# Projections and V of an attention block in float32r parts, with another order of the first loads

**Profiler page.** How to read it: one execution, slowest core, us unless ns; L and a number is a source line. 1 busy time by engine, 2 the same in 40 slices (tenths; PEclk the granted TensorE clock), 3 DMA queues, 4 the chain that set the end, 5 groups by cost and what they waited for, 6 DMA issues and landing times.

```text
span 2496.8 us, 51679 instructions
## 1 busy us (share of the span) xinstructions
PE 2316.9 (93%) x19216; PEld 1386.2 (56%) x19216; DVE 2052.5 (82%) x3101; ACT 1720.9 (69%) x2423; POOL 527.2 (21%) x490
## 2 busy tenths in 40 slices
PE   5999999999999999999999998652999999999992
PEld 2333333333333333333333333542999999999992
DVE  5788888888889889889889990772898899988995
ACT  0177777777777777777777777223878888788871
POOL 1021021021021020120120004573222222222222
PEclk6599999999999999999999999665999999999996
DMA  8022022032031031130130200246445554555325
GB/s 252 1 73 65 2 76 62 1 84 54 1 90 48 6 103 31 30 95 14 40 98 2 69 1 6 86 141 200 122 121 140 171 128 122 138 132 164 60 49 150
DMA packets 123896, 201.36 MB, mean 81 GB/s; under 512 B 20064, under 2 KB 79840, under 8 KB 117600
## 3 DMA queue, kind: packets, MB, share of 16 engines
q1 hardware_dynamic: 100064, 167.35, 22.8%
q0 software_dynamic: 21888, 28.72, 6.1%
q10 hardware_dynamic: 1792, 3.15, 0.5%
HBM read 191.33 MB, written 74.42 MB: 106 GB/s over the span
## 4 chain that ended last, share of the span: by engine, by line
PE 88%; POOL 3%; DVE 3%; issue 2%; ACT 2%; DMA 2%; SPq 0%; POOLq 0%; ACTq 0%; DVEq 0%
PE bank L650 23%; PE wide L630 17%; PE bank L780 14%; PE wide L799 14%; PE wide L615 13%; POOL slots L563 3%; PE bank L678 3%; PE bank L687 2%; PE wide L765 1%; ACT probs L869 1%; PE bank L669 1%; DVE mpart L976 1%; DMA probs<-probs 1%; DVE stat L1239 0%; DVE v_all L1227 0%
## 5 line engine op out<-in xcount | busy, mean ns | idle before, releaser
L976 DVE TENSOR_REDUCE mpart<-wide 128x2 f32<-128x1024 f32 x1024 | 1246.9, 1225 | 189.7 <-PE wide L615 175.9
L869 ACT ACTIVATE probs<-wide 128x1024 f32<-128x1024 f32 x1024 | 1048.2, 1024 | 341.7 <-PE wide L630 337.5
L650 PE MATMUL bank<-probs,vw 128*20 128x256 f32 x8192 | 644.4, 386 | 4.7 <-ACT part L860 0.6
L630 PE MATMUL wide<-kq 50*128 50x512 f32 x2048 | 513.3, 498 | 0.8 <-DVE mpart L976 0.8
L615 PE MATMUL wide<-kq 48*128 48x512 f32 x2048 | 469.8, 456 | 23.3 <-DMA kq<-halves 19.4
L630 PEld LDWEIGHTS wide<-kq 50*128 50x128 f32 x2048 | 191.0, 183 | 408.2 <-issue 272.8
L799 PE MATMUL wide<-x_r,w_r 128*128 128x256 f32 x2880 | 401.8, 286 | 6.6 <-DVE w_r L1131 5.1
L780 PE MATMUL bank<-w_r,h_r 128*128 128x256 f32 x2880 | 384.3, 283 | 1.1 <-DVE free L1179 1.1
L799 PEld LDWEIGHTS wide<-x_r,w_r 128*128 128x128 f32 x2880 | 369.1, 193 | 7.3 <-issue 5.2
L780 PEld LDWEIGHTS bank<-w_r,h_r 128*128 128x128 f32 x2880 | 362.6, 192 | 1.3 <-DVE free L1179 1.3
L929 ACT ACTIVATE free<-wide,bup_sb 128x256 f32<-128x256 f32 x480 | 246.6, 514 | 131.6 <-PE wide L799 129.6
(11 more groups left out here) (143 smaller groups left out, 1314.6 us busy)
## 6 DMA issues: line engine op xcount, KB each, us to landing
v_all<-w_exp SPq DMA_DIRECT2D x120, 1024.0 KB
halves<-hl SPq DMA_DIRECT2D x64, 512.0 KB, 3.8
kq<-halves SPq DMA_DIRECT2D x112, 192.0 KB, 4.1
free<-slots SPq DMA_DIRECT2D x60, 264.0 KB, 3.2
bdn_sb<-b_exp SPq DMA_DIRECT2D x60, 128.0 KB, 2.1
swapped<-plain SPq DMA_DIRECT2D x56, 128.0 KB, 2.3
v_all<-x_t SPq DMA_DIRECT2D x8, 512.0 KB, 9.0
v_all<-x SPq DMA_DIRECT2D x4, 1024.0 KB, 10.3
```

Source lines behind the costliest of these rows:

```text
L630: last = nc.tensor.matmul(dst[:, e * QC:(e + 1) * QC], kq[rows, g % 2, 1, kt // NQ, pr, kt % NQ * P:(kt % NQ + 1) * P], kq[rows, g % 2, 0, ...
L650: last = nc.tensor.matmul(banks[6][32 * h:32 * h + VW, cols], vw[:, g % 2, kt, h, :], probs[:, step % 2, h, cols], start=(kt == 0 and half ...
L869: nc.scalar.activation(probs[:, step % 2, 2 * pr:2 * pr + 2, :], wide[PLACE["P2", slot] % 3][:, :].rearrange("p (e c) -> p e c", e=2), ACT ...
L976: nc.vector.tensor_reduce(mpart[:, bn % 2, :, pr, t, kc], wide[PLACE["P1", n] % 3][:, :].rearrange("p (e c) -> p e c", e=2), X, ALU.max).t ...
```

**Timings so far.**

- time, median of 3 runs: 2500.63 us (2499.86 to 2501.21)
- the profiled execution's own time: 2498.58 us
- its span: 2496.8 us
- TensorE matmul busy: 2316.9 us (93%)
- VectorE busy: 2052.5 us (82%)
- ScalarE busy: 1720.9 us (69%)
- GpSimd busy: 527.2 us (21%)
- chain that ended last: TensorE 88% of the span
- projections A (L678), busy: 78.3 us
- V (L687), busy: 61.4 us

**Computes.**

```python
q, k, v = x @ wq.T + bq, x @ wk.T + bk, x @ wv.T + bv   # x: (2, 2048, 256), 16 heads of 16
q = q * cos + rotate_half(q) * sin                      # and k the same
scores = einsum('bhqd,bhkd->bhqk', q, k) / sqrt(16)
out = einsum('bhqk,bhkd->bhqd', softmax(scores), v)
x = layernorm(x + out @ wo.T + bo)
```

**Change tried.** x and the weights of the projections are loaded as float32 into space that the second operand slot uses later, and split in a high part (ScalarE) and a low part (GpSimd), both float32r. A and V jobs then make three products, high x high, high x low, low x high. A is three items of two 512-column products, in place of four items of one 256-column float32 product; V stays at four items, of three products each. The first group's projections stay float32; chunk 0 is projected a second time with the rows of the weights swapped, in place of the swap by DMA. Four V jobs stand in slots ahead of the first maximum scores, the next four in the slots after, and the second batch's eight in one group. The second batch's x is loaded, and split on GpSimd, during the group before that. Chunks 2 and 3 of the head are rotated between the first reductions on VectorE, and SyncE issues their reads. `hl` has two buffers instead of four.

```diff
-    hl = sb("hl", [P, CPB, 2, QC], f32r)
+    hl = sb("hl", [P, 2, 2, QC], f32r)
+    wqk_r = sb("wqk_r", [P, GPB, 2, DC, P], f32r)
+    xr = nc.alloc_sbuf_tensor_at("xr", [P, CPB, 2, DC, QC], f32r, offset=v_at)
+    wv_r = sb("wv_r", [P, 2, DC, D], f32r)
...
-        for i in range(4):
-            put(SLOTS * (n // CPB) + (8, 20, 40, 52)[n % CPB] + i, ("A", n, i, i == 3))
-    V_AT = [-LEAD + 4 * k for k in range(8)] + [SLOTS * (k // 3) + (72, 80, 104)[k % 3] for k in range(8)]
+        for i in range(3):
+            put(SLOTS * (n // CPB) + (8, 20, 40, 52)[n % CPB] + i, ("A", n, i, i == 2))
+    HEAD = LEAD + 16
+    V_AT = [-HEAD + 4 * k for k in range(8)] + [SLOTS * (GPB - 1) + k for k in (12, 16, 28, 32, 44, 48, 57, 61)]
...
+    for c in range(CPB):
+        SP_AT.setdefault(SLOTS * (GPB - 2) + (68, 79, 90, 110)[c], []).append(("X", c))
+        POOL_AT.setdefault(SLOTS * (GPB - 2) + (71, 82, 93, 113)[c], []).append(("X", c))
...
# SyncE
-            swap_first(0)
-            for c in range(CPB):
-                if c + 1 < CPB:
-                    swap_first(c + 1)
+            sp.wait_ge(s_fhl, 1)
+            write_halves(0, 0)
+            for c in range(1, CPB):
+                swap_first(c)
+            for c in range(1, CPB):
                 sp.wait_ge(s_fhl, c + 1)
                 write_halves(0, c)
+                if c >= 2:
+                    sp.wait_ge(s_hld[c % 2], 64)
+                    read_halves(sp, 0, c)
...
# GpSimd, ahead of its slots
+            for c in range(CPB):
+                pool.wait_ge(s_xhi, c + 1)
+                nc.gpsimd.tensor_tensor(xr[:, c, 1], x_raw[:, c], xr[:, c, 0].bitcast(f32), ALU.subtract).then_inc(s_xlo, 1)
+                if c == 0:
+                    pool.wait_ge(s_whi, 1)
+                    nc.gpsimd.tensor_tensor(wv_r[:, 1], wv_raw[:, :, :], wv_r[:, 0].bitcast(f32), ALU.subtract).then_inc(s_wlo, 1)
...
# TensorE
+            project_first(0, wqk_raw[:, 0], 0)
+            pe.wait_ge(s_wsw, 16)
+            project_first(0, wsw_raw, 4)
...
-                    last = nc.tensor.matmul(banks[7][:, cols], wqk_sb[:, g % GPB, dc], xt_sb[:, chunk, dc, cols],
-                                            start=(dc == 0), stop=(dc == DC - 1))
+                    for dc, (a, b) in ORDER[2 * i:2 * i + 2]:
+                        last = nc.tensor.matmul(banks[7], wqk_r[:, g % GPB, a, dc], xr[:, c, b, dc],
+                                                start=(dc + a + b == 0), stop=(dc == DC - 1 and a == 1))
...
-                    last = nc.tensor.matmul(banks[7][:, tile % 2 * D:(tile % 2 + 1) * D], xt_sb[:, chunk, dc, t * P:(t + 1) * P],
-                                            wv_sb[:, dc], start=(dc == 0), stop=(dc == DC - 1))
+                    for a, b in PAIRS:
+                        last = nc.tensor.matmul(banks[7][:, tile % 2 * D:(tile % 2 + 1) * D], xr[:, c, a, dc, t * P:(t + 1) * P],
+                                                wv_r[:, b, dc], start=(dc + a + b == 0), stop=(dc == DC - 1 and a == 1))
...
-            for slot in range(-LEAD, ALL):
+            for slot in range(-HEAD, ALL):
                 if slot >= 0:
                     scores(slot)
-                if slot + LEAD < ALL:
+                if 0 <= slot + LEAD < ALL:
                     max_scores(slot + LEAD)
...
# ScalarE
+            x_high(0)
...
+            act.wait_ge(s_wv, 16)
+            nc.scalar.activation(wv_r[:, 0], wv_raw[:, :, :], ACT.Copy).then_inc(s_whi, 1)
+            x_high(1)
+            store_first(1)
+            x_high(2)
+            store_first(2)
+            x_high(3)
+            store_first(3)
+            for c in range(2):
+                act.wait_ge(s_hld[c % 2], 32 * (c // 2 + 1))
...
                 read_halves(act, 0, c)
+                if c == 0:
...
+                    nc.scalar.activation(wqk_r[:, :, 0], wqk_raw[:, :, :, :], ACT.Copy).then_inc(s_whi, 1)
...
-            for slot in range(-LEAD, ALL):
+            for slot in range(-HEAD, ALL):
...
# VectorE
+            rotate_first(0)
+            rotate_first(1)
...
                     reduce_scores(slot + LEAD)
+                if slot + LEAD in (3, 7):
+                    rotate_first(2 + (slot + LEAD) // 4)
```

More of the change, by code:

```diff
@@ L61, with program @@
 EPS = 1e-5
-def program(nc, x, x_t, w_qk, w_v, w_o, b_qk, b_v, b_o, rope, w_gate, w_exp, b_exp, out):
+def program(nc, x, x_t, w_qk, w_sw, w_v, w_o, b_qk, b_v, b_o, rope, w_gate, w_exp, b_exp, out):
     def sb(name, shape, dt=f32):
@@ L78, in program @@
     rope_sb = sb("rope_sb", [P, CPB, 2, QC])
-    hl = sb("hl", [P, CPB, 2, QC], f32r)
+    hl = sb("hl", [P, 2, 2, QC], f32r)
+    wqk_r = sb("wqk_r", [P, GPB, 2, DC, P], f32r)
+    v_at = -(-nc.sbuf_base // 32) * 32
     v_all = sb("v_all", [P, NG, TPB, GW])
@@ L83, in program @@
     identf, identb = sb("identf", [P, P]), sb("identb", [P, P], bf16)
[L86 to L89, removed]
+    xr = nc.alloc_sbuf_tensor_at("xr", [P, CPB, 2, DC, QC], f32r, offset=v_at)
+    x_raw = nc.alloc_sbuf_tensor_at("x_raw", [P, CPB, DC, QC], f32, offset=kq_at + 4 * 4 * S)
+    wqk_raw = nc.alloc_sbuf_tensor_at("wqk_raw", [P, GPB, DC, P], f32, offset=kq_at + 6 * 4 * S)
+    wv_raw = nc.alloc_sbuf_tensor_at("wv_raw", [P, DC, D], f32, offset=kq_at + 6 * 4 * S + 4 * GPB * DC * P)
+    wsw_raw = nc.alloc_sbuf_tensor_at("wsw_raw", [P, DC, P], f32, offset=kq_at + 6 * 4 * S + 4 * (GPB * DC * P + DC * D))
+    wv_r = sb("wv_r", [P, 2, DC, D], f32r)
+    bqk_sb = sb("bqk_sb", [P, GPB + 1])
     bv_sb = sb("bv_sb", [P, D])
+    stage_at = -(-nc.sbuf_base // 32) * 32
     plain, swapped = sb("plain", [P, QC]), sb("swapped", [P, QC])
+    stage = nc.alloc_sbuf_tensor_at("stage", [P, DC, QC], f32, offset=stage_at)
     vw = sb("vw", [P, 2, TPB, HPG, VW])
@@ L171, in program @@
     banks += [nc.alloc_psum_tensor(f"bank{i}", [P, QC], f32)[:, :] for i in range(6, 8)]
+    s_wall, s_wsw = sem("wqk_rest_loaded"), sem("wsw_loaded")
+    s_whi, s_wlo = sem("weights_high"), sem("weights_low")
+    s_xhi, s_xlo = sem("x_high"), sem("x_low")
+    s_next, s_nexthi, s_nextlo = sem("next_x_loaded"), sem("next_x_high"), sem("next_x_low")
     s_wqk, s_bqk, s_wv, s_bv, s_bo_ld = sem("wqk_loaded"), sem("bqk_loaded"), sem("wv_loaded"), sem("bv_loaded"), sem("bo_loaded")
-    s_xt = [sem(f"xt_loaded_{i}") for i in range(NC)]
+    s_xt = [sem(f"xt_loaded_{i}") for i in range(CPB)]
     s_rope = [sem(f"rope_loaded_{i}") for i in range(CPB)]
@@ L184, in program @@
     s_chain, s_hl = sem("rope_step"), sem("halves_made")
-    s_hld = [sem(f"halves_written_{c}") for c in range(CPB)]
+    s_hld = [sem(f"halves_written_{c}") for c in range(2)]
     s_kqd = [[sem(f"operand_{slot}_{c}") for c in range(CPB)] for slot in range(2)]
@@ L294, in program @@
     PAIRS = ((0, 0), (0, 1), (1, 0))
+    ORDER = [(dc, pair) for dc in range(DC) for pair in PAIRS]
     DOWN_LAG = 4
@@ L308, in _ @@
         def _(sp):
-            sp.dma_start(wqk_sb[:, 0], w_qk[:, 0]).then_inc(s_wqk, 16)
+            sp.dma_start(wqk_raw[:, 0], w_qk[:, 0]).then_inc(s_wqk, 16)
+            sp.dma_start(x_raw[:, 0], x_t[0]).then_inc(s_xt[0], 16)
+            sp.dma_start(wsw_raw[:, :, :], w_sw).then_inc(s_wsw, 16)
             sp.dma_start(bqk_sb[:, :], b_qk).then_inc(s_bqk, 16)
-            for c in range(CPB):
-                sp.dma_start(xt_sb[:, c], x_t[c]).then_inc(s_xt[c], 16)
+            sp.dma_start(rope_sb[:, 0], rope[0]).then_inc(s_rope[0], 16)
+            for c in range(1, CPB):
+                sp.dma_start(x_raw[:, c], x_t[c]).then_inc(s_xt[c], 16)
+            sp.dma_start(wv_raw[:, :, :], w_v).then_inc(s_wv, 16)
+            for c in range(1, CPB):
                 sp.dma_start(rope_sb[:, c], rope[c]).then_inc(s_rope[c], 16)
-            sp.dma_start(wv_sb[:], w_v).then_inc(s_wv, 16)
+            sp.dma_start(wqk_raw[:, 1:GPB], w_qk[:, 1:GPB]).then_inc(s_wall, 16)
             def write_halves(g, c):
-                sp.dma_start(halves[g, c, 0:2].rearrange("k p q -> p k q"), hl[:, c].bitcast(f32)).then_inc(s_hld[c], 16)
+                sp.dma_start(halves[g, c, 0:2].rearrange("k p q -> p k q"), hl[:, c % 2].bitcast(f32)).then_inc(s_hld[c % 2], 16)
                 sp.dma_start(halves[g, c, 2:4].rearrange("k p q -> p k q"),
-                             hl[:, c, 0:1].bitcast(f32).to_broadcast([P, 2, QC])).then_inc(s_hld[c], 16)
+                             hl[:, c % 2, 0:1].bitcast(f32).to_broadcast([P, 2, QC])).then_inc(s_hld[c % 2], 16)
             def swap_first(c):
-                sp.wait_ge(s_firstev, c + 1)
+                sp.wait_ge(s_firstev, c + 2)
                 for half in range(2):
@@ L326, in swap_first @@
                                  probs[TILE * (1 - half):TILE * (2 - half), c // 2, 2 * (c % 2)]).then_inc(s_fswap[c], 16)
-            swap_first(0)
-            for c in range(CPB):
-                if c + 1 < CPB:
-                    swap_first(c + 1)
+            sp.wait_ge(s_fhl, 1)
+            write_halves(0, 0)
```

(121 more changed lines are left out.)

**Estimate beforehand.** TensorE was taken to pace the kernel while attention runs. Savings of 27 us for projections, 7 for later V units and 7 for the head sum to 41 us, giving about 2459 us, range 2447 to 2471.

**Outcome.** The kernel now needs 0.61% less time.

The changed kernel takes 2484.69 us in the median (2473.29 to 2494.77), the kernel before 2499.63 us (2491.73 to 2501.28), in eight runs each: 15 us less, a ratio of 0.9939 with a 95% interval of 0.9911 to 0.9967. It is 0.6% faster, by a third of what was forecast, and the time lies above the forecast range.

What follows compares the result with a forecast made beforehand.

Steps and rivals of the forecast that it cites:

- the price of the new item: Projection item of two float32r products on bank 7 during attention: 0.50 us, less 0.08 of absorbed waiting, so 0.42 us.
- the head: Stretch before the first scores, at half clock: maximum scores start later but their slots take less, a gain of 7 us.
- The projections: Projection items in attention slots: a chunk falls from 2.24 to 1.26 us, so 28 chunks save 27 us.
- The later V units: Eight later V units, 32 items, during attention: each item falls from 0.56 to 0.34 us, saving 7 us.
- the forecast 58: 44 maximum-score slots: sixteen with a V item at 1.5 us, 28 at 1.1, plus 3 for two rotations; 58 instead of 75.
- the forecast 45: Start of the maximum scores: at 45 us instead of 35, as V units 1 to 3 stand ahead and wait for stores.
- What was feared: Attention: TensorE waits on VectorE, clock falls to head's level; one group of 128 slots costs 100 us, about 2560; slower 0.02.

**Why the prediction was only partly right.**

The direction was right and the size was not: 41 us were forecast and 15 us measured. The main cause is that a projection item did not get shorter: it held TensorE for 0.63 us before and 0.66 after, and only their number fell, from four to three a chunk. That is 17.5 of the 32.5 us by which the traced pair fell short of the forecast. The step of the prediction that failed is the price of the new item, 0.42 us, which had no term for what an item costs besides its columns; a second one is the head, where the first operand was to come earlier and came later.

**The projections were to save 27 us and saved 9.5.** I had priced an item of two float32r products at 0.50 us, less 0.08 us of waiting that it would fill: 0.42. The product was sized well: with one, two and six products in an item it took 0.43, 0.66 and 1.58 us, 0.23 for each product of 512 columns, where I took 0.25. What I left out are the 0.20 us that every one of these items costs besides, whatever it holds. The old price of 0.56 us was a difference of whole slots and so had any such part in it (no run varied the old item, so its share is not measured); the new one was put together from a rate in the experts, where products follow one another, and had none. From the item's start to the next score product, four items of 0.63 us became three of 0.66, 2.52 against 1.98 us for a chunk. Of these 0.54 us, 0.34 show in the groups: groups 4 to 6, which hold no V work, fell by 4.05 us (537.18 to 533.13) for twelve chunks, which makes 9.5 us over the 28 chunks of seven groups. The waiting was not filled either: over a plain slot of 1.31 us a slot with an item came to 1.87 us before and to 1.94 after, so the new item cost 0.64 us of the path, not 0.42, and four times 0.56 became three times 0.64.

The Trainium skill, on its page "FP8 and Floating Point Precision", section "TensorE Precision Notes", says that true FP32 makes four passes through the array. By that rule the old item of 256 columns streams 1024 columns and the new one, two times 512, the same number; the trace agrees, with 0.63 and 0.66 us. By the same rule six products of 512 columns stream three quarters of what a chunk streamed in float32; measured, 2.52 us became 1.98.

**The later V units were to save 7 us and saved 3.** A V item costs 14.9 / 32 = 0.47 us above its slot (the group that holds all eight units takes 192.6 us, one without 177.7), not 0.34; before it was 0.56. A fixed part like that of the projections is the likely reason, but no run varied the products of a V item.

**The head was to gain 7 us and lost 4.** It was foreseen that V units 1 to 3, the second to fourth V job, stand ahead of the maximum scores and hold their start. The 44 slots of maximum scores took 58.1 us for the forecast 58, but that sum came out by luck: the sixteen slots with a V item took 27.4 us, not 24, and only one slot came out longer, by 0.7 us, where 3 us were set down for two rotations that VectorE makes in between. The start came at 52.45 us instead of the forecast 45. I had the first operand come earlier than before; it was ready to be written at 24.7 us, where it had been at 20.9. Its rotation and split, five steps on VectorE, took 12.1 us, not the 3.2 of before, since GpSimd's splits of x, new in that stretch, ran beside them. With these splits put behind the first two rotations the same five steps took 3.2 us, slot 0 came at 100.1 instead of 110.5, and the kernel took 2473.98 us, where the changed kernel took 2488.63 in the same round of runs. With the V units put back among the maximum scores, and the rotation still slow, slot 0 came at 104.0 and the kernel took 2481.31 us. The rest of the loss lies behind slot 0: in the traced execution the clock rose to full at about 127 us instead of 118, and group 0 takes 5.2 us longer than other groups without V; before, it took 2.0 us longer (187.8, less 179.1 and twelve V items of 0.56). This part is one of the execution and not shown to be one of the change: in a second trace of the changed kernel the clock rose at 148 us and group 0 took 192.6.

The Trainium skill's page "SBUF — State Buffer", section "Who interferes with whom", says that a VectorE instruction with two SBUF inputs contends with a GpSimd instruction that reads SBUF, and that the pair of ports they share is locked rather than split. The trace agrees for the four steps with two inputs (0.69 us alone, 1.75 to 2.76 beside a subtraction of GpSimd), and a step that ran beside a GpSimd memset, which only writes, kept its 0.69 us. The cast, with one input, went from 0.43 to 2.45 us as well.

**The sum.** In the traced pair: 9.5 for the projections and 3 for V, less 0.6 for slot 0 and 3.2 for the low clock behind it, makes 8.7 us; the spans differ by 8.5. That the medians differ by 15 is not taken apart by any trace. Executions of one kernel differ by as much: in two traces of the changed kernel group 0 took 182.9 and 192.6 us, as the clock rose earlier or later, and the part behind the attention differed by 8 us, as one VectorE instruction took 8.26 or 0.80 us. It took 8.27 in the trace of before, so that it cancels in the traced pair.

**What was feared did not come.** The prediction feared that TensorE, with less to do, would wait for VectorE until the clock fell. TensorE did not run short of work: with half of the projections' products left out a group fell by their full time, 2.8 us, and in the traced execution the clock stayed at full from 127 us to the end of attention.

**What to carry to other kernels.**

Price the old and the new form of a small job in the same way, at the place where it stands: here a job laid between other products cost 0.20 us besides its columns, so that fewer and longer items are worth something of their own (all six products in one item took another 1.1 us off a group). Count the products as well as their rate: a chunk's six float32r products of 512 columns took 1.98 us where its four float32 products of 256 took 2.52. Before a new task goes to GpSimd, look at what VectorE does in that stretch, even where both engines have time to spare.

**What was not expected of the hardware.**

Beside GpSimd's subtractions VectorE's steps took two and a half to almost six times as long (0.68 to 1.75 us, 0.43 to 2.45), and each ended 0.3 to 0.6 us after one of those (the first step at 14.94 us, the subtraction at 14.39), as if it had waited for it. GpSimd lost far less: its last three subtractions of x took 8.06 us beside VectorE and 7.00 us without it, in the run that put them later.

Something like it happens far from the change, too. Behind the attention one VectorE instruction on 128 x 8 values took 7.8 to 8.3 us in four of the seven traces, that of the kernel before among them, and 0.5 to 0.8 us in the other three. GpSimd made a row of additions beside it each time. Each time the instruction ended 0.02 to 0.03 us after one of these: in the long cases after the very last, eleven or twelve additions on, in the short ones while more were to come. No run moved the additions, so that they hold the instruction up is argued from these times alone, and what decides between the two cases stays open.

In two executions of the changed kernel the clock rose at different times after slot 0, with TensorE at work almost throughout (15.9 of 16.5 us from slot 0 to the rise in the first, 40.4 of 41.0 in the second). Busy windows of the first and of the second trace (PEclk is the mean granted clock, 0.50 is 1.2 GHz and 1.00 is 2.4 GHz):

```profile
100.00:130.00 30.00, 26.24 (x125) 9.00 (x125) 23.88 (x22) 10.00 (x11) 0.71 (x1) 0.55 0.00 1
130.00:140.00 10.00, 9.96 (x88) 3.80 (x80) 8.21 (x7) 7.39 (x9) 3.32 (x3) 1.00 0.13 28
```

```profile
100.00:130.00 30.00, 27.20 (x120) 9.20 (x120) 21.27 (x19) 10.23 (x10) 0.00 (x0) 0.50 0.00 1
130.00:140.00 10.00, 10.00 (x53) 3.36 (x54) 4.77 (x4) 4.78 (x5) 2.72 (x3) 0.50 0.13 28
```

In the second, TensorE was busy for all of 130 to 140 us and made 53 matmuls, against 88 at full clock. No change here was made to move that moment, and what sets it stays open.
